# One program instead of two for projection and attention, and the last sums by plain loads, TensorE and GpSimd

### What does this kernel compute?

```python
def reference(x, W_qkv, W_proj, gate_w, w_gate, w_up, w_down):      # x: 1 x 2048 x 512
    q, k, v = split(layernorm(x) @ W_qkv.T, 3)                      # 16 heads of 32
    attn = where(causal, q @ k.T / sqrt(512), -inf)
    x = x + layernorm((softmax(attn) @ v) @ W_proj.T)
    h = layernorm(x)
    scores = softmax(h @ gate_w.T)                                  # 16 experts
    topk_w, topk_idx = top_k(scores, 6)
    y = 0
    for e in range(16):
        out = (silu(h @ w_gate[e].T) * (h @ w_up[e].T)) @ w_down[e].T   # hidden width 352
        y = y + weight_of(e) * out                                  # 0 where e isn't among the 6
    return x + layernorm(y)
```

### Which lines change?

The first two programs become one: every engine runs its projection part and goes on to its attention part with no barrier between, and the buffers that both use are guarded by waits on semaphores (`units`). The score banks of attention now lie first in PSUM and those of the maxima behind them. The semaphores of the projection are cleared in the middle of head 0.

At the end, the scatters of the last block of tiles (one expert) wait for those of earlier blocks alone. The first sum is loaded by plain transfers, issued by SyncE in nine pieces, into the weight buffers. Ten tiles are added by TensorE, which multiplies both tiles by the identity into one PSUM bank, and six by GpSimd. Of each quarter's statistics, three tiles are VectorE's, as before, and one is ScalarE's, by a pass that sums and a pass that sums squares. ScalarE's centring waits for the means and no longer for the inverse deviation; the small steps before the inverse deviation move from GpSimd to VectorE.

The diff, with the indentation that the joining of the two stages changes left out:

```diff
-def stage_embed_qkv(nc, x_dram, wqkv_dram, rows, v_all, ident, ln_consts, qk_dram, multi, stack1, early_landed, head0_max_landed, parked, masks):
+def embed_qkv(nc, ctx, space, x_dram, wqkv_dram, rows, v_all, ident, ln_consts, qk_dram, multi, stack1, early_landed,
+              head0_max_landed, parked, masks):
 
-
-    with ExitStack() as ctx:
-        sb = lambda n, s, d: ctx.enter_context(nc.sbuf_tensor(n, s, d))
-        pb = lambda n, s: ctx.enter_context(nc.psum_tensor(n, s, F32))
+    sb = lambda n, s, d: space.enter_context(nc.sbuf_tensor(n, s, d))
+    pb = lambda n, s: space.enter_context(nc.psum_tensor(n, s, F32))
...
-        block = ctx.enter_context(nc.Block())
...
-        @block.sync
-        def _(sp):
+    def sync_part(sp):
...
-    return spent
+    return (sync_part, pool_part, act_part, dve_part, pe_part), (unit_ready, unit_lo_done, head0_ones), spent
...
-        mp = pb("a_mp", [P, 2, NB])
         sp_ = pb("a_sp", [P, 2, 2, NB])
+    mp = pb("a_mp", [P, 2, NB])
...
-            sp.sem_clear(range(spent[0].num, spent[-1].num + 1))
+        sp.wait_ge(units[0], QK_UNITS)
...
+            if first:
+                sp.wait_ge(pv_done, NS // 2)
+                sp.sem_clear(range(spent[0].num, spent[-1].num + 1))
...
                         if first:
                             pe.wait_ge(head0_max_landed, 32)
+                        pe.wait_ge(units[2], 2)
...
                         if first:
                             pe.wait_ge(early_landed[1], 16 * KQ_LOADS)
+                        pe.wait_ge(units[1], QK_UNITS)
...
+        with ExitStack() as space:
+            embed, units, spent = embed_qkv(nc, early, space, x_dram, wqkv_dram, rows, v_all, ident, ln_consts, qk_dram, multi,
+                                            stack1, early_landed, head0_max_landed, parked, masks)
+        attend = attention(nc, ctx, rows, v_all, ident, qk_dram, multi, stack1, early_landed, head0_max_landed, parked, masks, flat,
+                           wproj_dram, wgate_dram, wproj_landed, units, spent)
+        with nc.Block() as block:
+
+            @block.sync
+            def _(sp):
+                embed[0](sp)
+                attend[0](sp)
...
+            @block.tensor
+            def _(pe):
+                embed[4](pe)
+                attend[4](pe)
...
+BANKS = 8
+BY_ACT = 3
+POOL_SUMS = (0, 2, 12, 13, 14, 15)
+PE_SUMS = tuple(t for t in range(NT) if t not in POOL_SUMS)
+LAST_LOADS = ((0, 1), (1, 2)) + tuple((t, t + 2) for t in range(2, NT, 2))
+LAST_LOAD_OF = [q for q, (lo, hi) in enumerate(LAST_LOADS) for _ in range(lo, hi)]
...
+        def last_tiles(lo, hi):
+
+            slot = w_raw[0] if lo < 8 else w_raw[1]
+            return slot[:, lo % 8 * D:(lo % 8 + hi - lo) * D].rearrange("p (n d) -> p n d", d=D)
+
+        def bank(n):
+
+            return (rank_ps[:, :], list_ps[:, :], ht_ps[:, :], gp, up, at_ps, yp[1], yp[0])[n % BANKS]
+
+        def summed(t):
+
+            return final_tile(t) if t in POOL_SUMS else bank(PE_SUMS.index(t))
+
+        def wait_summed(eng, t):
+
+            if t in POOL_SUMS:
+                eng.wait_ge(pool_summed, POOL_SUMS.index(t) + 1)
+            else:
+                eng.wait_ge(pe_summed, PE_SUMS.index(t) + 1)
...
+            sp.wait_ge(w_lo_done, splits_before(BLOCKS))
+            sp.wait_ge(y_added[0], added(TILES - 1))
+            for q, (lo, hi) in enumerate(LAST_LOADS):
+                sp.dma_start(last_tiles(lo, hi), sum_rows(0, lo, hi)).then_inc(acc_summed[q], 16)
...
-                if added(t) > 16:
+                if BLOCK_OF[t] == BLOCK_OF[TILES - 1]:
+                    pool.wait_ge(y_added[sum_of(t)], added(FIRST[BLOCKS - 1] - 1))
+                elif added(t) > 16:
...
-            pool.wait_ge(y_added[0], added(TILES - 1))
+            def add_loaded(t):
+                pool.wait_ge(acc_summed[LAST_LOAD_OF[t]], 16)
+                nc.gpsimd.tensor_tensor(final_tile(t), final_tile(t), last_tiles(t, t + 1)[:, 0, :], ALU.add).then_inc(pool_summed, 1)
             for i in range(3):
                 pool.wait_ge(folded[i], 16)
-            for q in range(NT // 2):
-                lo, hi = 2 * q, 2 * q + 2
-                if q < 4:
-                    dst = flat[:, lo * D:hi * D].rearrange("p (n d) -> p n d", n=2)
-                elif q < 7:
-                    dst = late[:, lo - 8:hi - 8, :]
-                if q < 7:
-                    nc.gpsimd.dma_start(dst, sum_rows(0, lo, hi), accum_op=ALU.add).then_inc(acc_summed[q], 16)
-                else:
-                    for t in range(lo, hi):
-                        nc.gpsimd.dma_start(final_tile(t), acc_dram[0][t * P:(t + 1) * P, :], accum_op=ALU.add
-                                            ).then_inc(acc_summed[q], 16)
+            add_loaded(0)
+            add_loaded(2)
             for q in range(NT // 4):
-                pool.wait_ge(aggr, 4 * q + 4)
+                pool.wait_ge(veps_done, q + 1)
+                pool.wait_ge(act_var, 4 * q + 4)
                 four = slice(4 * q, 4 * q + 4)
-                nc.gpsimd.tensor_scalar(minus[:, four], mv[:, four, 0:1], -1.0, None, ALU.mult).then_inc(veps_done, 1)
-                nc.gpsimd.tensor_scalar(veps[:, four], mv[:, four, 1:2], EPS, None, ALU.add).then_inc(veps_done, 1)
-                pool.wait_ge(veps_done, 2 * q + 2)
                 nc.gpsimd.tensor_tensor(rstd[:, four], veps[:, four], ln_consts[:, 1:2].to_broadcast([P, 4]).unsqueeze(2),
                                         ALU.pow).then_inc(rstd_done, 1)
+                if q < 2:
+                    add_loaded(12 + 2 * q)
+                    add_loaded(13 + 2 * q)
...
-                act.wait_ge(rstd_done, q + 1)
+                t = 4 * q + BY_ACT
+                wait_summed(act, t)
+                copied = w_hi[0][:, 0:D] if t in POOL_SUMS else final_tile(t)
+                nc.scalar.activation(copied, summed(t), ACT.Identity, accum_out=act_sum[:, t]).then_inc(act_var, 1)
+                act.wait_ge(act_var, 4 * q + 1)
+                nc.scalar.activation(minus[:, t], act_sum[:, t], ACT.Copy, scale=-1.0 / D).then_inc(act_var, 1)
+                act.wait_ge(act_var, 4 * q + 2)
+                nc.scalar.activation(w_hi[0][:, 0:D], final_tile(t), ACT.Square, bias=minus[:, t], accum_out=act_square[:, t]).then_inc(act_var, 1)
+                act.wait_ge(act_var, 4 * q + 3)
+                nc.scalar.activation(veps[:, t], act_square[:, t], ACT.Copy, scale=1.0 / D, bias=EPS).then_inc(act_var, 1)
+                act.wait_ge(veps_done, q + 1)
                 for t in range(4 * q, 4 * q + 4):
-                    nc.scalar.activation(final_tile(t), final_tile(t), ACT.Identity, bias=minus[:, t]).then_inc(centred, 1)
+                    nc.scalar.activation(final_tile(t), summed(t) if t % 4 < BY_ACT else final_tile(t), ACT.Identity, bias=minus[:, t]
+                                         ).then_inc(centred, 1)
...
             def statistics(q):
-                for t in range(4 * q, 4 * q + 4):
-                    if t % 2 == 0:
-                        dve.wait_ge(acc_summed[t // 2], 16 if t < NT - 2 else 32)
-                    nc.vector.bn_stats(st[:, t], final_tile(t)).then_inc(stats, 1)
-                for t in range(4 * q, 4 * q + 4):
-                    dve.wait_ge(stats, t + 1)
-                    nc.vector.bn_aggr(mv[:, t], st[:, t]).then_inc(aggr, 1)
+                by_dve = slice(4 * q, 4 * q + BY_ACT)
+                for t in range(4 * q, 4 * q + BY_ACT):
+                    wait_summed(dve, t)
+                    nc.vector.bn_stats(st[:, t], summed(t)).then_inc(stats, 1)
+                for t in range(4 * q, 4 * q + BY_ACT):
+                    dve.wait_ge(stats, 2 * BY_ACT * q + t - 4 * q + 1)
+                    nc.vector.bn_aggr(mv[:, t], st[:, t]).then_inc(stats, 1)
+                dve.wait_ge(stats, 2 * BY_ACT * (q + 1))
+                nc.vector.tensor_scalar(minus[:, by_dve], mv[:, by_dve, 0:1], -1.0, None, ALU.mult)
+                nc.vector.tensor_scalar(veps[:, by_dve], mv[:, by_dve, 1:2], EPS, None, ALU.add).then_inc(veps_done, 1)
...
+            pe.wait_ge(tables, TABLES)
+            pe.wait_ge(act_done, TILES)
+            for n, t in enumerate(PE_SUMS[:BANKS]):
+                if n == 0:
+                    pe.wait_ge(folded[0], 16)
+                if t == 8:
+                    pe.wait_ge(folded[1], 16)
+                if bank(n) is yp[1]:
+                    pe.wait_ge(y_done, TILES - 1)
+                if bank(n) is yp[0]:
+                    pe.wait_ge(y_done, TILES)
+                nc.tensor.matmul(bank(n), ident[:], final_tile(t), start=True, stop=False)
+            for n, t in enumerate(PE_SUMS):
+                if n >= BANKS:
+                    pe.wait_ge(centred, PE_SUMS[n - BANKS] + 1)
+                    nc.tensor.matmul(bank(n), ident[:], final_tile(t), start=True, stop=False)
+                pe.wait_ge(acc_summed[LAST_LOAD_OF[t]], 16)
```

(192 more changed lines are left out.)

1087 lines of the change are left out of this document (533 added, 554 removed).

### Where does the old version spend its time?

One profiled execution on the slowest core, in us unless ns is written; L12 is line 12 of the kernel. 1 busy time (PEld: TensorE's weight loads), 2 busy tenths in 40 slices (PEclk: granted clock), 3 DMA queues, 4 the chain that ended last, 5 costly groups with the idle time before them and its releaser, 6 DMA issues.

```text
span 1770.4 us, 30423 instructions
## 1 busy us (share of the span) xinstructions
PE 1652.7 (93%) x9215; PEld 1370.4 (77%) x9215; DVE 1165.8 (66%) x2386; ACT 1099.6 (62%) x1668; POOL 955.6 (54%) x841
## 2 busy tenths in 40 slices
PE   6999999999999999998885999999999999999990
PEld 6977676677776777775664999999999999999980
DVE  5526677777777777776578665665665566566534
ACT  2221778788778878776477565665665565556542
POOL 2321687788888888886553334343343433334324
PEclk9999899999999999999996999999999999999995
DMA  7576122221111111120571988888887788788768
GB/s 224 168 210 182 50 53 69 60 60 48 48 48 48 48 48 48 48 58 23 183 286 51 320 241 228 261 250 226 265 247 194 229 259 219 213 237 232 220 158 196
DMA packets 103091, 276.86 MB, mean 156 GB/s; under 512 B 19721, under 2 KB 37513, under 8 KB 93001
## 3 DMA queue, kind: packets, MB, share of 16 engines
q1 hardware_dynamic: 75353, 209.09, 36.2%
q0 software_dynamic: 27632, 66.46, 18.1%
HBM read 194.75 MB, written 63.72 MB: 146 GB/s over the span
## 4 chain that ended last, share of the span: by engine, by line
PE 41%; DVE 3%; DMA 3%; POOL 3%; issue 1%; ACT 1%; SPq 0%; POOLq 0%; DVEq 0%; ACTq 0%
PE p_prj L86 24%; PE p_at_ps L86 6%; PE p_logit_ps L86 6%; PE p_ht_ps L1949 3%; PE p_at_ps L1972 2%; DMA m_gate<-acc_rows 1%; DMA acc_rows<-m_y_out,m_row_ids 1%; POOL rows L1342 1%; POOL p_rstd L1328 1%; DVE r_lane_hot L1655 1%; ACT r_edge_hot L1431 1%; DVE p_st L1667 1%; DVE p_st L1661 1%; DMA m_w_raw<-wexp 1%; DMA chosen_rows<-chosen_of 0%
## 5 line engine op out<-in xcount | busy, mean ns | idle before, releaser
L689 POOL TENSOR_TENSOR prob_lo<-prob,prob_hi 128x1024 fp32r<-128x1024 f32 x217 | 465.6, 2166 | 131.0 <-DVE prob_hi L769 128.8
L741 DVE TENSOR_REDUCE part_max<-a_mp 128x1 f32<-128x512 f32 (+2 forms) x600 | 359.1, 610 | 72.2 <-PE a_mp L824 42.7
L1364 POOL DMA_INDIRECT acc_rows<-m_y_out,m_row_ids x108 | 175.5, 1625 | 414.7 <-ACT m_y_out L1535 386.0
L725 ACT ACTIVATE prob<-a_sp 128x1024 f32<-128x1024 f32 x320 | 293.5, 929 | 70.8 <-PE a_sp L887 39.7
L86 PE MATMUL p_prj<-m_w_hi,m_ht_hi 128*128 128x352 f32 x888 | 297.4, 335 | 1.7 <-DVE m_ht_lo L1763 1.5
L86 PE MATMUL p_prj<-m_w_lo,m_ht_hi 128*128 128x352 f32 x888 | 288.1, 324 | 0.0
L86 PE MATMUL p_prj<-m_w_hi,m_ht_lo 128*128 128x352 f32 x888 | 287.6, 324 | 0.0
L1787 DVE TENSOR_TENSOR m_w_lo<-m_w_raw,m_w_hi 128x704 fp32r<-128x704 f32 (+1 forms) x357 | 270.7, 797 | 23.1 <-ACT m_w_hi L1541 22.7
L1541 ACT ACTIVATE m_w_hi<-m_w_raw 128x704 fp32r<-128x704 f32 (+1 forms) x357 | 229.0, 714 | 19.0 <-PE p_prj L86 16.9
L1773 DVE TENSOR_TENSOR m_at_lo<-p_at_ps,m_at_hi 128x384 fp32r<-128x384 f32 x111 | 61.8, 557 | 252.6 <-ACT m_at_hi L1527 252.6
L712 ACT ACTIVATE prob_hi<-prob 128x1024 fp32r<-128x1024 f32 x216 | 203.3, 941 | 6.9
(11 more groups left out here) (253 smaller groups left out, 3363.6 us busy)
## 6 DMA issues: line engine op xcount, KB each, us to landing
m_w_raw<-wexp SPq DMA_DIRECT2D x51, 1408.0 KB, 6.9
m_w_raw<-wexp SPq DMA_DIRECT2D x51, 768.0 KB, 6.3
qk_parts<-rows SPq DMA_DIRECT2D x64, 256.0 KB, 3.2
multi<-qk_parts SPq DMA_DIRECT2D x42, 256.0 KB, 4.8
acc_rows<-p_zeros SPq DMA_DIRECT2D x2, 4352.0 KB, 17.5
v_head<-v_all SPq DMA_DIRECT2D x16, 520.0 KB, 3.1
k_stack<-qk_parts SPq DMA_DIRECT2D x21, 256.0 KB, 4.1
q_stack<-qk_parts SPq DMA_DIRECT2D x21, 256.0 KB, 6.1
```

What stands on the lines that cost most here:

```text
L689: nc.gpsimd.tensor_tensor(prob_lo[:, t % RING, :, c0:NB], prob[:, t % RING, :, c0:NB], f32(prob_hi[:, t % RING, :, c0:NB]), ALU.subtract). ...
L725: nc.scalar.activation(prob[:, t % RING, :, c0:NB], sp_[:, t % 2, :, c0:NB], ACT.Exp, scale=SCALE).then_inc(prob_ready, 1)
L741: nc.vector.reduce_max(part_max[:, qb, kb:kb + 1], mp[:, n % 2, 0:width], AX_X).then_inc(piece_done, 1)
L1364: nc.gpsimd.indirect_dma_start(acc_dram[sum_of(t)], bass.IndirectOffsetOnAxis(ap=row_id(t), axis=0), y_out[:, t % 4, :], None, compute_op= ...
```

### What were the times without the change?

| what | value |
|---|---|
| time, median of 3 executions | 1771.99 us (1769.54 to 1774.25) |
| time of the profiled execution, beside its span | 1772.13 us, span 1770.4 us |
| mean granted TensorE clock | 0.971 |
| busy: PE, DVE, ACT, POOL | 93%, 66%, 62%, 54% of the span |
| DMA issue `m_w_raw<-wexp`, 1408 KB each | median 6.9 us from issue to landing |
| DMA issue `out<-rows`, 256 KB each | median 3.8 us to landing between 1700 and 1771 us |

### Did it help?

About level: a run takes 0.48% less time than it did.

The kernel after takes 1763.24 us (median of 5 executions, 1760.7 to 1763.73) against 1770.71 us for the kernel before beside it: a ratio of 0.9952, with a 95% interval of 0.9937 to 0.9966. That is 7.5 us off, where 13.5 were forecast.

A forecast was written before the change was run, and what follows sets the result against it. The prediction took TensorE as the bound where projection meets attention, and a chain of transfers at the end. 1772 less 10 (end), 1.7 (pause) and 2 (clock) gave about 1758.5 us, in 1752 to 1765.

The forecast's parts named there:

- 10 us for the end: At the kernel's end, the last multiply and store finish near 1760 instead of 1770.4 us, the scatter's 2.3 us included.
- The pause between projection and attention: Between last projection and first attention matmul, TensorE's 2.65 us idle time, ended by the barrier, shrinks by 1.5 to 2 us.
- The clock behind the pause: From 190 to 200 us, TensorE's granted clock of 0.69 may stay higher after a shorter pause; 2 us counted.
- The last scatter: At the end, the last output tile's scatter leaves at once instead of waiting for the scatter before it: 2.3 us.
- The plain loads: Behind the last scatter's landing, loads without GpSimd issue need about 20 us or less, instead of 27.7 us for 4.2 MB.
- ScalarE's passes: At the end, two statistics and four centring passes per quarter, 0.69 us each, 16.6 us in all, help set the pace.
- GpSimd's late sums: At the end, GpSimd's third inverse deviation stands behind these sums, helping set the pace; no separate size given.
- the sharing of the DMA engines: At the end, loads and stores share the engines, helping set the pace; no separate size given.

### Why was the prediction right in direction and its parts were mis-sized?

The change made the kernel 7.5 us faster (1770.7 to 1763.2 us). The forecast was 1758.5 us, in 1752 to 1765, and a gain of 13.5. The main cause is the new end: put in alone, with projection and attention left as two programs, it gave 1763.6 us. The stretch from ScalarE's last output pass to the end of the span, called the end here, fell from 45.6 us to 38.2, and to 39.1 with the new end alone. That the time lies in the range, near its upper bound, is owed to the width of the range more than to the terms: of 10 us for the end, 1.7 for the pause and 2 for the clock, the end gave 6.4 to 7.3 and the other two nothing that the times show.

- **The pause between projection and attention, counted at 1.5 to 2 us.** It shrank by 1.3 us, from 2.65 to 1.31, since TensorE then waits for the maxima's transfer. Nothing of it shows in the time: the joined stage alone took 1771.8 us against 1770.3. Most of it is given back at the next boundary, between attention and routing, where TensorE's pause is 1.90 us in both kernels with separate stages (that before and that with the new end alone) and 2.89 or 2.90 in all six with the joined one (that after and five of its variants). The prediction looked at one boundary and took the others as fixed.
- **The clock behind the pause, counted at 2 us.** This was a hope, and it held in some executions only. In the kernel before, a granted clock of 0.80 and 0.69 in the two windows from 180 to 200 us is some 5.1 us lost (0.20 and 0.31 of 10 us each, an estimate). Of the six joined kernels two lost 1.7 us by the same sum, one 1.8 and one 3.4, and two lost 5.1 as before; what decides this was not tried. From the first attention matmul to ScalarE's fifth copy of an attention output (`o_sb`) pass 50.1 and 50.3 us with separate stages and 49.1 to 50.1 with the joined one, so at best some 1.2 us were won.
- **The last scatter, counted at 2.3 us.** Right: it left 2.47 us behind the last output pass and now leaves 0.27 behind it. With the last block's waits put back the end grew by 2.4 to 3.4 us.
- **The plain loads and what paces the end behind them.** It was right that the loads would shorten much (counted at about 20 us or less at the rate of the weights, they went from 27.7 us to at most 14.6 behind the scatter's landing) and that something else would then set the pace, but wrong what: the forecast named ScalarE's passes, GpSimd's late sums and the sharing of the DMA engines. It is VectorE, busy for 10.93 of the 11 us from 1745 to 1756. With all statistics put on VectorE, and ScalarE relieved of them, the end grew by 1.9 to 2.8 us. With accumulating loads instead of plain ones it grew by 2.8 to 3.7 us. So 13 us of saved transfer are worth some 3 us, about half of the gain at the end; the free scatters and the new statistics make the other half (3.5 us, from 45.4 to 41.9, with the accumulating loads kept). The end gained 6.4 to 7.3 us in the traces where the sum had 10. No run relieved VectorE without loading another engine, so what a lighter VectorE would gain isn't shown.
- **GpSimd's sums cost VectorE time as well.** VectorE's first four multiply-adds took 4.76 us while GpSimd added two tiles, and the longest of the four 1762 ns. With those sums made by TensorE the four took 2.73 us, the longest 744 ns. That kernel was no faster (1764.1 us), as TensorE then ended the last sum 30.7 us behind the last output pass, where GpSimd had ended it at 25.4. The Trainium skill, "SBUF — State Buffer", section "SBUF: two separate sides", says that VectorE and GpSimd share one pair of ports, which an instruction of VectorE with two inputs from SBUF (against one of GpSimd that reads SBUF) or an instruction of GpSimd holds whole until it ends. The trace agrees: the multiply-add has two inputs from SBUF, GpSimd's sum reads SBUF, and the 1.02 us that the longest lost is less than one such sum (1.26 us).

Open: the shorter pause less the longer one leaves 0.3 us, and the clock up to a microsecond more, yet the joined stage alone measured 0.1% slower (1.0001 to 1.0019); what takes that was not tried. The traces differ from the times here: the first matmul of routing starts at 835.7 to 837.3 us in the six joined kernels and at 838.5 and 838.6 in the two with separate stages. But the traced execution of the joined stage alone took 1768.3 us; three of its eleven executions took 1768.2 to 1768.9 and eight 1771.3 to 1775.5, and no trace shows where those eight lose it. Nor was it tried why the second boundary costs 1 us more. GpSimd's last operation before it and its first behind it lie 0.32 us apart with separate stages and 1.32 with the joined one, and the profile lists no operation between them in either.

### What carries over to other kernels?

Before counting a faster transfer as gained, add up the work of every engine that follows it: here VectorE was busy for 19.8 of the 21 us from 1735 to 1756, and 13 us of saved transfer shrank to 3. A barrier taken away is worth what the next wait leaves, less what later boundaries take back, so look at all boundaries of the trace. Sums moved to GpSimd aren't free where VectorE is the pacer.

### What did the runs show of the hardware?

- Accumulating loads of 128 x 512 float32 tiles filled the DMA engines at about 205 GB/s, and plain loads of the same rows reached 411 GB/s. The Trainium skill, "DMA: Bandwidth & Descriptors", section "SWDGE vs HWDGE vs iDMA", has accumulating transfers issued by GpSimd alone. The trace agrees as far as it goes: in the kernel after, with plain loads, 4.19 MB have left GpSimd's queue (66.46 to 62.27 MB) for SyncE's; no run here issued an accumulating transfer from another engine.
- A pass of ScalarE that also sums its rows is followed by a separate instruction that reads the sum, which takes 0.19 us.
- The barrier between attention and routing cost TensorE 1.90 us, or 2.89 to 2.90 us when the two programs ahead of it had been joined into one, eight kernels of eight.
